# Weights of the second projection and of the logits stage loaded and split inside the attentions in front of them

**Profile.** How to read it: one execution, slowest core, us unless ns; L and a number is a source line. 1 busy time by engine, 2 the same in 40 slices (tenths; PEclk the granted TensorE clock), 3 DMA queues, 4 the chain that set the end, 5 groups by cost and what they waited for, 6 DMA issues and landing times. The chain is left out here.

```text
span 3334.2 us, 52360 instructions
## 1 busy us (share of the span) xinstructions
PE 2832.8 (85%) x16808; PEld 1304.5 (39%) x16808; DVE 2030.4 (61%) x4130; ACT 1445.3 (43%) x2105; POOL 931.2 (28%) x1108
## 2 busy tenths in 40 slices
PE   5768888859999999299979999999565999898898
PEld 2323333324444444144423333333233446665343
DVE  5668888844554443233346666665585676765885
ACT  3436666642222232134325555555366115664232
POOL 2422212212233333134321111111375002231762
PEclk8879999989999999699979999999787999999899
DMA  4221211221111200322233222321686216987642
GB/s 144 87 56 42 46 45 42 50 73 26 38 51 48 54 14 13 154 77 90 101 95 75 65 65 70 75 65 43 189 285 229 89 35 234 308 292 254 210 133 101
DMA packets 236778, 347.21 MB, mean 104 GB/s; under 512 B 97511, under 2 KB 131943, under 8 KB 228048
## 3 DMA queue, kind: packets, MB, share of 16 engines
q1 hardware_dynamic: 220256, 307.60, 30.0%
q0 software_dynamic: 15360, 30.26, 3.1%
q10 hardware_dynamic: 1008, 7.34, 0.6%
HBM read 242.78 MB, written 122.16 MB: 109 GB/s over the span
## 5 line engine op out<-in xcount | busy, mean ns | idle before, releaser
L792 DVE TENSOR_REDUCE b_mx<-b_pS 128x1 f32<-128x512 f32 (+3 forms) x1536 | 788.4, 553 | 269.0 <-PE b_pS L675 203.7
L757 ACT ACTIVATE b_pt<-b_pA 128x1024 bf16<-128x1024 f32 (+7 forms) x768 | 580.1, 808 | 522.7 <-PE b_pA L697 516.2
L675 PE MATMUL b_pS<-b_ks,b_qs 96*128 96x512 bf16 (+7 forms) x1536 | 487.7, 340 | 110.4 <-DVE b_mx L792 64.8
L654 POOL TENSOR_SCALAR_AFFINE_SELECT b_pt<-b_pt 128x256 bf16<-128x256 bf16 (+1 forms) x512 | 201.9, 406 | 960.3 <-ACT b_pt L757 960.1
L711 PE MATMUL b_pO<-b_pt,b_vt 128*33 128x512 f32 (+7 forms) x2304 | 382.8, 439 | 0.2
L697 PE MATMUL b_pA<-b_qs,b_ks 97*128 97x512 f16 (+7 forms) x1536 | 370.8, 327 | 3.6 <-ACT b_pt L757 3.5
L2204 PE MATMUL m_pG<-m_xT,we 128*128 128x512 f16 x1536 | 344.1, 381 | 7.2 <-DMA m_xT<-xnt 7.2
L1289 PE MATMUL d_pG<-d_xT,Wg 128*128 128x512 bf16 x1408 | 314.7, 382 | 20.4 <-DVE d_xT L1451 19.7
L675 PEld LDWEIGHTS b_pS<-b_ks,b_qs 96*128 96x128 bf16 (+1 forms) x1536 | 148.2, 97 | 457.3 <-DVE b_mx L792 339.6
L1301 PE MATMUL d_pY<-Wd,d_hT 128*128 128x512 f16 x1056 | 232.8, 379 | 5.0 <-POOL d_hT L1382 5.0
L679 PE MATMUL b_pS<-identb,mask_qk 128*128 128x128 bf16 x1024 | 229.7, 225 | 0.0
(11 more groups left out here) (283 smaller groups left out, 3894.8 us busy)
## 6 DMA issues: line engine op xcount, KB each, us to landing
qk<-a_qk SPq DMA_DIRECT2D x24, 1024.0 KB, 4.1
b_qs<-qk SPq DMA_DIRECT2D x128, 128.0 KB, 2.8
b_ks<-qk SPq DMA_DIRECT2D x128, 128.0 KB, 3.0
ot<-b_ot SPq DMA_DIRECT2D x128, 128.0 KB
m_ws<-in_L_ffn_Wg SPq DMA_DIRECT2D x64, 256.0 KB, 4.4
m_ws<-in_L_ffn_Wu SPq DMA_DIRECT2D x64, 256.0 KB, 4.6
m_ws<-in_L_ffn_Wd SPq DMA_DIRECT2D x64, 256.0 KB, 5.5
yb<-m_ye SPq DMA_DIRECT2D x64, 256.0 KB, 4.3
```

The source lines that it names most:

```text
L654: nc.gpsimd.affine_select(out=diag, in_=diag, compare_op=ALU.is_ge, fill=0.0, base=0, pattern=[[0, 2], [1, P]], channel_multiplier=-1).the ...
L675: last = nc.tensor.matmul(pS[:, slot, 0:w], qs[u][0:KR, a, i * P:(i + 1) * P], ks[u][0:KR, a, half * CH:half * CH + w], start=True, stop=n ...
L757: nc.scalar.activation(pt[:, n % RINGP, :, 0:w], pA[:, n % 2, :, 0:w], ACT.Exp, scale=scale).then_inc(s_exp, 1)
L792: nc.vector.tensor_reduce(mx[:, half, a, i:i + 1], pS[:, (u * USES + idx) % 2, 0:w], AX.X, ALU.max).then_inc(s_mx, 1)
```

**Timings so far.**

| | before |
|---|---|
| median of 3 runs | 3333.86 us (3328.64 to 3334.98) |
| profiled execution, its own time | 3335.92 us |
| its span | 3334.2 us |
| PE busy | 2832.8 us (85%) |
| DVE busy | 2030.4 us (61%) |
| ACT busy | 1445.3 us (43%) |
| POOL busy | 931.2 us (28%) |
| mean granted TensorE clock | 0.935 |
| `Wqkv` in `a1_`: ScalarE / VectorE part of the split | 4 x 1.48 us / 4 x 1.76 us |
| `Wo` in `c1_`: ScalarE / VectorE part, both for 4 pieces | 2.19 us / 2.50 us |

**Reference program.**

```python
x = x + _layernorm(_L0_attn_ref(_layernorm(x), W_qkv, b_qkv, W_out, b_out))
x = x + _layernorm(_L0_ffn_ref(_layernorm(x), gate_up_packed, ..., down_scales))   # silu(g) * u, FP4 weights
# second layer, attention
kqv = _layernorm(x) @ Wqkv + bqkv               # 512 x 1536, 16 heads of 32
...                                             # causal softmax over keys, weighted values
x = x + _layernorm(out @ Wo + bo)               # 512 x 512
# second layer, mixture of 64 experts, 4 for each token
flat = _layernorm(x)
logits = flat @ Wr + router_bias                # 512 x 64
...
```

**Modification.** The first attention loads the four 128-row pieces of `Wqkv` in its first round and splits them: ScalarE ahead of each of the four units of the last round, VectorE after its last unit. The second attention does the same with `Wo` and `Wr`. `a1_` takes the weights as they are, starts the load of the first 512 tokens alone, then the biases, then the other tokens; VectorE normalises the first chunk before it touches the biases. To have the space, buffers of the first stage's unpacking lie in the later place of the weights (`room`), and `d0_` uses one buffer for two purposes (`xn = ya`).

```diff
 def project(...):
-        if exact:
-            with ExitStack() as inner:
-                stage = inner.enter_context(nc.sbuf_tensor(tag + "stage", [P, STAGES, 3 * D], F32))
-                split_weight(nc, a, [(wv, W[0], W[1])], stage)
...
             def _(sp):
                 sp.dma_start(bv_in[:, :], b_qkv[2 * D:3 * D].partition_broadcast(P)).then_inc(s_const, 16)
...
+                for lo, hi in zip(X_CUTS, X_CUTS[1:]):
+                    sp.dma_start(X[:, lo:hi, :], x_rows[:, lo:hi, :]).then_inc(s_x, 16)
...
             def _(dve):
-                dve.wait_ge(s_const, 32)
-                nc.vector.tensor_copy(bq[:, :], bq_in[:, :]).then_inc(s_const, 1)
-                nc.vector.tensor_copy(bv[:, :], bv_in[:, :]).then_inc(s_const, 1)
...
-                dve.wait_ge(*loaded[0])
+                dve.wait_ge(*first_in)
                 normalise(Steps(s_dve), 0)
+                dve.wait_ge(s_const, 32)
+                nc.vector.tensor_copy(bq[:, :], bq_in[:, :]).then_inc(s_bias, 1)
+                nc.vector.tensor_copy(bv[:, :], bv_in[:, :]).then_inc(s_bias, 1)
...
                 for b in range(BANKS):
                     turned(0, 0, b)
-                dve.wait_ge(*loaded[1])
+                dve.wait_ge(s_bias, 3)
+                dve.wait_ge(s_x, 16 * (len(X_CUTS) - 1))
 def attend_pairs(..., weights):
...
                 for u in range(SLOTS):
                     step(0, u, 3, u > 0)
+                    if u < len(weights):
+                        sp.dma_start(staged[u][...], weights[u][0]).then_inc(s_weight[u], 16)
...
+                def weight_high(i):
+                    act.wait_ge(s_weight[i], 16)
+                    nc.scalar.activation(weights[i][1], staged[i][every], ACT.Copy, scale=WS).then_inc(s_high, 1)
...
                 for u in range(SLOTS):
+                    if u < len(weights):
+                        weight_high(u)
                     step(R - 1, u, min(1, SLOTS - 1 - u))
...
                 for u in range(SLOTS):
                     step(R - 1, u, min(2, SLOTS - 1 - u))
+                for i in range(len(weights)):
+                    weight_low(i)
+                dve.wait_ge(s_low, len(weights))
 def merge_ffn(...):
-        xn = a.sb("xn", [P, TPC, D], BF16)
+        xn = ya
 def merge_route(...):
-                sp.dma_start(wst[:, :, :], w_out.rearrange("(k p) n -> p k n", p=P)).then_inc(s_w, 16)
                 heads_in(0)
...
-                sp.dma_start(wrst[:, :, :], w_r.rearrange("(k p) n -> p k n", p=P)).then_inc(s_wr, 16)
...
-                act.wait_ge(s_wr, 16)
-                nc.scalar.activation(Wr[0][:, :, :], wrst[:, :, :], ACT.Copy, scale=WS).then_inc(s_whi, 1)
...
-                dve.wait_ge(s_whi, KD + 1)
-                nc.vector.scalar_tensor_tensor(Wr[1][:, :, :], wrst[:, :, :], WS, Wr[0][:, :, :], ALU.mult, ALU.subtract
-                                               ).then_inc(s_wlo, 1)
 def layer_stack(...):
-            loaded = load_tokens(nc, "x2_in", X, X2)
+            first_in = start_loads(nc, "x2_first", [(X[:, 0:TPC, :], X2[:, 0:TPC, :])])
```

More of the change, by code:

```diff
@@ L120, in start_loads @@
     return s_in, 16 * len(pairs)
[L123 to L127, removed]
 def constants(nc, ident16, identb, mask_qk, eps_col):
@@ L149, in _, with project @@
             pool.wait_ge(s_made, 5)
[L152 to L189, removed]
+def project(nc, tag, X, x_rows, first_in, ident, eps_col, W, b_qkv, QK, V):
+    exact, parts = True, 2
+    X_CUTS = (TPC, NT // 4, NT // 2, 3 * NT // 4, NT)
     DT = F16 if exact else BF16
@@ L193, in project @@
         a = Phase(nc, ctx, tag)
-        W = [a.sb(f"W{p}", [P, KD, 3 * D], DT) for p in range(parts)]
         bq = a.sb("bq", [P, 2 * D // P], F32)
@@ L198, in project @@
         bv_in = a.sb("bv_in", [P, D], F32 if exact else BF16)
-        s_w = a.sem("w_in")
-        wv = w_qkv.rearrange("(k p) n -> p k n", p=P)
-        if exact:
-            with ExitStack() as inner:
-                stage = inner.enter_context(nc.sbuf_tensor(tag + "stage", [P, STAGES, 3 * D], F32))
-                split_weight(nc, a, [(wv, W[0], W[1])], stage)
+        s_x = a.sem("x_in")
+        s_bias = a.sem("bias")
         st = a.sb("st", [P, TPC, 6], F32)
@@ L254, in _ @@
             def _(sp):
-                if not exact:
-                    sp.dma_start(W[0][:, :, :], wv).then_inc(s_w, 16)
                 sp.dma_start(bv_in[:, :], b_qkv[2 * D:3 * D].partition_broadcast(P)).then_inc(s_const, 16)
@@ L332, in pair_of_chunks @@
                                 turned(c + 1, 1 - u, t + 2)
-                dve.wait_ge(*loaded[0])
+                dve.wait_ge(*first_in)
                 normalise(Steps(s_dve), 0)
+                dve.wait_ge(s_const, 32)
+                nc.vector.tensor_copy(bq[:, :], bq_in[:, :]).then_inc(s_bias, 1)
+                nc.vector.tensor_copy(bv[:, :], bv_in[:, :]).then_inc(s_bias, 1)
+                nc.vector.memset(vs[:, :, :, :, HD:HD + 1], 1.0).then_inc(s_bias, 1)
                 for b in range(BANKS):
                     turned(0, 0, b)
-                dve.wait_ge(*loaded[1])
+                dve.wait_ge(s_bias, 3)
+                dve.wait_ge(s_x, 16 * (len(X_CUTS) - 1))
                 with dve.Fori(0, NCH // 2 - 1) as it:
@@ L345, in _ @@
                 pool.sem_inc(s_xn, 1)
-                if not exact:
-                    return
-                pool.wait_ge(s_const, 35)
                 def low(c, k):
@@ L372, in _ @@
             def _(act):
-                act.wait_ge(s_const, 35 if exact else 36)
-                if exact:
-                    act.sem_inc(s_q32, 4)
+                act.sem_inc(s_q32, 4)
                 act.sem_inc(s_qdone, QD)
@@ L415, in _ @@
                         high(0, k)
+                act.wait_ge(s_bias, 3)
                 with act.Fori(0, NCH // 2 - 1) as it:
@@ L421, in _ @@
             def _(pe):
-                if not exact:
-                    pe.wait_ge(s_w, 16)
                 pe.sem_inc(s_pT, 1)
@@ L504, in rows_at, with attend_pairs @@
     return [(2, per * (n - NKEY // 2) + i) for i in range(2 * per)]
-def attend_pairs(nc, tag, exact, scale, identf, identb, mask_qk, QK, V, OT, SM, RS):
+def attend_pairs(nc, tag, exact, scale, identf, identb, mask_qk, QK, V, OT, SM, RS, weights):
     DT = F16 if exact else BF16
@@ L530, in attend_pairs @@
         rc = a_.sb("rc", [P, SUMP], F32)
+        staged = [a_.sb(f"staged{i}", hi.shape, F32) for i, (src, hi, lo) in enumerate(weights)]
+        s_weight = [a_.sem(f"weight{i}") for i in range(len(weights))]
+        s_high = a_.sem("weight_high")
+        s_low = a_.sem("weight_low")
         s_init = a_.sem("init")
@@ L624, in _ @@
                     step(0, u, 3, u > 0)
+                    if u < len(weights):
+                        sp.dma_start(staged[u][tuple(slice(None) for _ in staged[u].shape)], weights[u][0]
+                                     ).then_inc(s_weight[u], 16)
                 with sp.Fori(1, R - 1) as r:
@@ L778, in _ @@
                     exponentials(0, 0, n)
+                def weight_high(i):
+                    every = tuple(slice(None) for _ in staged[i].shape)
+                    act.wait_ge(s_weight[i], 16)
+                    nc.scalar.activation(weights[i][1], staged[i][every], ACT.Copy, scale=WS).then_inc(s_high, 1)
                 with act.Fori(0, R - 1) as r:
@@ L844, in _, with weight_low, project_unpack @@
                         step(r, u, 2)
+                def weight_low(i):
+                    every = tuple(slice(None) for _ in staged[i].shape)
+                    dve.wait_ge(s_high, i + 1)
+                    nc.vector.scalar_tensor_tensor(weights[i][2], staged[i][every], WS, weights[i][1], ALU.mult,
+                                                   ALU.subtract).then_inc(s_low, 1)
                 for u in range(SLOTS):
                     step(R - 1, u, min(2, SLOTS - 1 - u))
+                for i in range(len(weights)):
+                    weight_low(i)
+                dve.wait_ge(s_low, len(weights))
 FS = 16.0
 HS = 2.0 ** -8
-def project_unpack(nc, tag, X, x_rows, first_in, identb, eps_col, w_qkv, b_qkv, QK, V, words, scales, raw, Wg, Wd):
+def project_unpack(nc, tag, X, x_rows, first_in, identb, eps_col, w_qkv, b_qkv, QK, V, words, scales, raw, Wg, Wd, room):
     VW = V.shape[1] // HEADS
@@ L881, in project_unpack @@
         factor_down = a.sb("factor_down", [P, (NB + NR) * 2 * dw], F32)
-        sign = a.sb("sign", [P, KD, gw], I32)
-        bits_gu = a.sb("bits_gu", [P, KD, gw], I32)
-        bits_main = a.sb("bits_main", [P, NB, KD, dw], I32)
+        words_gu, words_f = KD * gw, 2 * KD * gw
+        sign = room[:, 0:words_gu].bitcast(I32).rearrange("p (r o) -> p r o", r=KD)
+        bits_gu = room[:, words_gu:2 * words_gu].bitcast(I32).rearrange("p (r o) -> p r o", r=KD)
+        bits_main = room[:, 4 * words_gu:4 * words_gu + NB * KD * dw].bitcast(I32).rearrange("p (b r o) -> p b r o", b=NB, r=KD)
```

(41 more changed lines are left out.)

**Effect.** New time over old: 0.9915, so faster.

| | before | changed |
|---|---|---|
| median | 3331.25 us (3327.27 to 3334.98, 4 runs) | 3300.39 us (3299.78 to 3303.1, 4 runs) |
| ratio | | 0.9915, 95% interval 0.9903 to 0.9927 |
| profiled execution, span | 3334.2 us | 3298.4 us |
| mean granted TensorE clock | 0.935 | 0.940 |

The kernel became 30.9 us faster by the medians; 35 were forecast. The two traces, cut at the same events, say where. The last column is the difference; each cut is the start of a load or product, as named, read to 0.1 us, so a difference can be 0.1 off.

The account below looks back on a forecast made before the run. The prediction took TensorE's waits at two seams, before the second projection and in the second merge, as the time to win: 3334 - 32 - 6 + 3 (splits) = 3299 us, 3290 to 3311 in 8 cases of 10.

Parts of the forecast that it names:

- the seam in front of the second projection: Between feed-forward stage and second projection: with weights already in place, normalisation needs only the first 1.05 MB; 32 us gained.
- the chain of 15.1 us to the first product: Before the second projection: the path from the first normalisation to the first product stays at 15.1 us.
- The other tokens cost nothing: Second projection: the tokens after the first 512 land by about 1393, when VectorE first needs them; nothing charged.
- 6 us back in the second merge: Second chunk's product: no wait for logits weights, 1 MB less ahead of attention outputs; 6 us there, mostly kept.
- the splits inside the attentions, 3 us: Weight splits moved into the attentions: 2 us lost in the first, through ScalarE's last-round roundings, 1 us in the second.
- VectorE's halves hide: End of the attentions: VectorE's part of the splits costs nothing, as VectorE is nearly idle (3.19 of 24 us).

**Why the prediction was right.**

**The main cause** is the seam in front of the second projection, where TensorE stands still until the first 512 tokens are normalised. The first product comes 33.3 us sooner after the last down product of the feed-forward stage (35.3 us, was 68.6), and that is more than the whole measured gain of 30.9 us. The prediction put 32 us on it: the first 512 tokens land, VectorE normalises, and the chain of 15.1 us to the first product stays as it was. It landed them 1.4 us too late (4.6 us after the issue, not 6.0); the chain took 15.2 us.

Two parts make the gain, and each was run by itself. Before, the 3.1 MB of weights were queued behind 8.4 MB of tokens. With the weights still loaded and split in the seam but queued ahead of the other tokens, the kernel took 3315.8 us where the kernel before took 3329.0 (ratio 0.9962, 0.9947 to 0.9976), and the seam was 17.0 us shorter. With the weights gone but the first normalisation waiting for all the tokens, it took 3323.4 us (0.9983, 0.9974 to 0.9993), the seam 14.2 us shorter; of these the first attention, which then does the splits, took 6.3 back. Neither is the whole; the full change needs both. The Trainium skill, page "DMA: Bandwidth & Descriptors", section "Queues, rings and completion order", says that each DMA engine takes the descriptors of a ring in order. The traces agree: the first piece of the weights was in use 20.7 us after its issue behind 8.4 MB, and 5.75 us behind 1 MB.

**The other tokens cost nothing**, as forecast, though not for the reason given, that they land when VectorE first needs them. They came 24.1 us after the first issue (23 were forecast), but VectorE was ready for them 4.5 us sooner and waited. TensorE had 20.9 us of products of the first chunk meanwhile.

**The step that failed: 6 us back in the second merge.** The prediction held that the product of the second 512 tokens waited for the weights of the logits, and that 6 us come back there without that wait. In the two traces it was 1.6 us (37.8 us after the stage's first load, was 39.4), and 2.7 in the whole stage. The wait of VectorE ahead of this chunk was named after the load that ended it, and that load was only one of several in a queue. With it gone, the router's bias, the next in the queue, ended the wait (9.35 us). With that bias loaded early as well, the second chunk's heads ended it, 2.4 us sooner. Taking 1 MB out from ahead of the first heads gave 0.3 us at the first product. These sizes come from single traces, and the stage scatters: with the new merge program the second chunk's product stood 36.5 to 39.0 us after the first load in five traces, with the old one 39.4 and 41.7 us in two. By the means that is 2.4 us, and 3.8 in the whole stage (235.5 to 238.4 us against 238.2 and 243.7). Both means are under the 6 us forecast, and neither is well sized.

**The term that was too small: the splits inside the attentions, 3 us.** The prediction gave 2 us to ScalarE's four roundings in the last round of the first attention and 1 us to those of the second, and nothing to VectorE's subtractions. The first attention became 6.1 us longer. The second shows no cost: 662.0 and 663.1 us with the old program, 661.1 to 662.7 with the new in six traces, each counted from the last product of the projection to the first load of the merge. Of the 6.1 us, 5.1 lie in the last unit of two heads (24.7 us, was 19.55). The other 1.0 stands in the first round, before any weight is loaded, and is missing in another trace of the same program there, so it is scatter.

What failed is the sentence that VectorE's halves hide because VectorE is nearly idle there. VectorE had the time, but GpSimd was held up: beside the four subtractions, which read two operands from SBUF, GpSimd's selections went from 0.41 us to 1.39 and three times 1.92 us, four of them in 7.0 us, and TensorE needs each of them. With fills in place of the subtractions and ScalarE's fourth rounding moved one unit ahead, the last unit took 19.6 us as before. With the subtractions and the rounding moved it took 24.7; with the fills and the rounding in its place 22.3. So the two costs don't add: the subtractions alone make the whole loss, and without them the fourth rounding alone costs 2.8 us, more than its own 1.49. The first three roundings cost nothing: the unit before the last took 15.3 us with and without one. Two roundings in that unit, as when the fourth was moved there, cost 1.3 us.

The Trainium skill, page "SBUF — State Buffer", section "Who interferes with whom", says: "A DVE instruction with two SBUF inputs contends with a GpSimd instruction that reads SBUF". The traces agree with it: beside fills, which read nothing and took 0.70 us each, the selections took 0.41 us. No run here puts an operation with one SBUF input in that place, so that it is the second input that does it is not shown here. In the second attention the subtraction of `Wo` (2.27 us) met only one selection, which took 0.47 us.

With the subtractions, and with the fourth rounding alone, the loss goes along with a lower clock of TensorE. TensorE stood still for 0.65, 1.39 and 1.10 us in the changed kernel's last unit, the granted clock fell from 1.00 to 0.79 and then 0.50 (1.2 of 2.4 GHz) in stretches of 5 us and was 0.68 in the next, and four score products took 1.89 us twice and 1.67 once, not 1.04. With fills and the rounding in its place there was a gap of 1.43 us, and the clock was 0.58. With both causes away it stayed at 1.00. What the clock alone costs was not separated from the gaps.

**The time came out near** (3299 us forecast, 3300.4 measured) in part by luck. The forecast started from 3334 us, where four runs of the kernel before have a median of 3331.25, so 35 us of gain were forecast and 30.9 measured. In the gain the misses have both signs: the seam gave 1 us more than forecast and the projection behind it 1.6, as its first products no longer ran at half rate, the merge 3 to 4 less in these two traces, and the attentions cost 3 to 4 more.

**What to carry to other kernels.**

Look at a load queue in the order in which its bytes stand: what the first work needs goes first, and a wait that ends with one load can pass to the next load when that one is taken away, as it did here twice. Work moved under another stage is free only if the engine has time and its neighbours keep their access: an operation of VectorE with two SBUF operands beside GpSimd's short operations on the critical path is not free, even where VectorE idles. At the tail of a pipeline a small delay can cost more than itself: a rounding of 1.49 us cost 2.8 us in the last unit, with the granted clock of TensorE down behind the gap, and nothing in each of the units before.

**What the runs showed of the hardware.**

- Four subtractions of VectorE (128x1536) took 7.31 us and four selections of GpSimd (128x256) 7.01 us side by side. Each of these selections ended 0.26 us after the subtraction beside it. The subtractions suffer little: 1.69 us the first and 1.95 us each of the others (1.76 before the change). That looks like taking turns by whole instructions, which is an inference from these times.
- The second projection does not always start at full rate. With TensorE idle for 63.6 us (before) or 49.4 us (first normalisation waiting for all tokens) ahead of the transposes, the granted clock was still 0.50 when the first products began, and these ran at half rate; with 46.7 us (weights ahead of the rest) and 30.4 us (changed) it was 1.00 and they ran at full rate at once. The difference is 2.1 us in the first 96 products (22.95 against 20.89 us). That the length of the idle time decides it is not shown by these four traces.
- The same mixture stage took 734.2 to 742.9 us in eight traces, without a change in it, and the same merge stage 235.5 to 238.4 us in five: a difference of a few microseconds between two single traces of such a stage is no evidence. Other stretches repeat closely: the last unit of the first attention took 24.5 to 24.8 us in four traces with the subtractions, and 19.55 and 19.57 us in two without any split.
